# Leaving out the matmuls of ones in a post-norm attention and routed feed-forward kernel

**Profile.** The page is one execution under the profiler, slowest core; times in us unless marked ns, Lnnn a source line. Parts: engine busy times, 40 slices in busy tenths (PEclk is TensorE's granted clock), DMA queues, the critical chain, the costliest instruction groups (busy, mean ns, idle before and its releaser), DMA issues.

```text
span 218.4 us, 3854 instructions; the slowest of 8 cores (215.0 to 218.4 us)
## 1 busy us (share of the span) xinstructions
PE 198.5 (91%) x1478; PEld 142.2 (65%) x1478; DVE 151.7 (69%) x359; ACT 98.1 (45%) x174; POOL 104.8 (48%) x125
## 2 busy tenths in 40 slices
PE   8899999995994997999999999999999995989980
PEld 8788898884773785855555556465555574967860
DVE  0456599759949569889979797978531618866284
ACT  3568064223545022236657576666768640340200
POOL 8344053099579926301618585846332246253500
PEclk9998888888887587557888888888888899699998
DMA  5999800030349984943008900980091100000001
GB/s 129 291 263 338 255 5 0 0 144 20 124 156 227 279 203 99 239 144 148 3 0 186 286 17 0 210 205 5 3 341 43 51 2 3 2 0 0 3 28 70
DMA packets 11507, 24.68 MB, mean 113 GB/s; under 512 B 2768, under 2 KB 2976, under 8 KB 10400
## 3 DMA queue, kind: packets, MB, share of 16 engines
q1 hardware_dynamic: 11488, 24.43, 39.6%
HBM read 19.97 MB, written 4.46 MB: 112 GB/s over the span
## 4 chain that ended last, share of the span: by engine, by line
PE 59%; DVE 19%; issue 8%; POOL 8%; ACT 3%; DMA 2%; SPq 0%; DVEq 0%; POOLq 0%
PE ps L1116 12%; PE ps L1066 11%; PE ps L1102 10%; PE ps L267 6%; PE ps L269 6%; PE ps L268 6%; POOL turn L398 3%; DMA x_raw<-in_xT 2%; POOL parts L419 2%; DVE ps L773 2%; DVE swap L699 2%; DVE swap L697 2%; PE ps L1049 2%; DVE swap L704 2%; DVE turn L696 2%
## 5 line engine op out<-in xcount | busy, mean ns | idle before, releaser
L631 ACT ACTIVATE pt<-ps 128x480 f32<-128x480 f32 (+1 forms) x80 | 44.2, 557 | 27.0 <-PE ps L1102 26.0
L1066 PE MATMUL ps<-khr,qbd 128*128 128x512 f32 (+2 forms) x96 | 41.3, 483 | 2.0 <-DVE mx L775 1.5
L413 POOL TENSOR_SCALAR_AFFINE_SELECT pt<-pt 128x128 f32<-128x128 f32 x64 | 18.1, 310 | 46.1 <-ACT pt L631 46.1
L1102 PE MATMUL ps<-qst,kst 112*128 112x224 bf16 (+7 forms) x256 | 33.8, 251 | 0.0
L773 DVE CUSTOM_DVE_ANT_0 ps<-ps,cmask 128x128 f32<-128x128 f32 (+3 forms) x64 | 30.6, 509 | 4.6 <-PE ps L1066 4.3
L1116 PE MATMUL ps<-pt,vb 128*32 128x32 f32 (+7 forms) x512 | 31.2, 329 | 0.8 <-ACT yts L606 0.5
L775 DVE TENSOR_REDUCE mx<-ps 128x1 f32<-128x512 f32 x32 | 21.8, 689 | 6.6 <-PE ps L1066 6.4
L1066 PEld LDWEIGHTS ps<-khr,qbd 128*128 128x128 f32 x96 | 20.3, 235 | 9.1 <-DVE mx L775 3.5
L1102 PEld LDWEIGHTS ps<-qst,kst 112*128 112x128 bf16 x256 | 16.4, 104 | 13.7 <-ACT pt L631 6.3
L1116 PEld LDWEIGHTS ps<-pt,vb 128*32 128x32 f32 x512 | 11.0, 113 | 14.4 <-issue 10.2
L419 POOL TENSOR_TENSOR parts<-swap,parts 128x1024 bf16<-128x1024 f32 x5 | 12.4, 2493 | 11.3 <-ACT parts L536 11.1
(11 more groups left out here) (167 smaller groups left out, 394.2 us busy)
## 6 DMA issues: line engine op xcount, KB each, us to landing
kst<-k_parts_d SPq DMA_DIRECT2D x24, 256.0 KB, 6.0
k_parts_d<-parts SPq DMA_DIRECT2D x4, 768.0 KB, 5.2
x_raw<-in_xT SPq DMA_DIRECT2D x8, 256.0 KB, 7.1
wbl_raw<-in_B_T SPq DMA_DIRECT2D x2, 1024.0 KB, 7.6
qst<-q_parts_d SPq DMA_DIRECT2D x6, 256.0 KB, 5.0
wk_raw<-in_wkT SPq DMA_DIRECT2D x4, 256.0 KB, 6.8
wq_raw<-in_wqT SPq DMA_DIRECT2D x1, 1024.0 KB, 11.7
cs<-in_cs SPq DMA_DIRECT2D x1, 1024.0 KB, 13.8
```

Of the source, the lines that this page charges most:

```text
L413: gp.affine_select(out=blk, in_=blk, compare_op=ALU.is_ge, fill=0.0, base=SHARE - 1, pattern=[[0, HG], [SHARE, QB]], channel_multiplier=-1 ...
L631: act.activation(dst, src, ACT.Exp, scale=float(HD) ** -0.5).then_inc(S("exp_done"), 1)
L1066: last = pe.matmul(out[:, col:col + nk * P], qbd[g % QBD_BUFS][:, qb].rearrange("p h q -> p (h q)"), khr[:, a, P * k0:P * (k0 + nk)], star ...
L1102: last = pe.matmul(out[:, col:col + WIDTH[kb]], kst[a % 2][0:KX, h, P * kb:P * (kb + 1)], qst[0:KX, h, a, QB * kb:NQ], start=True, stop=True)
```

**Old kernel.**

- time, median of 2 runs: 219.45 us (218.91 to 219.98)
- the profiled execution: 220.13 us, span of its slowest core 218.4 us, spans of the others 215.0 to 216.8 us
- mean granted TensorE clock, slowest core: 0.820
- busy: PE, DVE, POOL, ACT: 198.5, 151.7, 104.8, 98.1 us
- chain that ended last: PE 59%, DVE 19%, issue 8%, POOL 8%, ACT 3%, DMA 2%
- matmuls of ones (L955): 138, 10.7 us busy

**Computes.**

```python
qkv = jnp.einsum('btc,oc->bto', x, w_attn)
...
q = _apply_rope(q, cos, sin); k = _apply_rope(k, cos, sin)
scores = jnp.einsum('bhqd,bhkd->bhqk', q, k) / jnp.sqrt(hd)
scores = jnp.where(causal, scores, -jnp.inf)
y = jnp.einsum('bhqk,bhkd->bhqd', softmax(scores), v)
...
y = y + jnp.einsum('bhqk,xhkd->bhqd', gating[0] * softmax(ascores), av)
attn = jnp.einsum('btc,oc->bto', y, w_proj)
...
x = _layernorm(x + attn)
base_out = jnp.einsum('bsi,oi->bso', x, base_w) + base_b
res_hidden = jnp.einsum('bsi,ri->bsr', x, A)
probs = softmax(jnp.einsum('bsi,ei->bse', x, router_w))
topw, topi = jax.lax.top_k(probs, 2)
...
delta = jnp.einsum('bse,bsr,eor->bso', combine, res_hidden, B)
x = _layernorm(x + base_out + delta * 0.5)
```

**Change tried.** All 138 matmuls of ones are left out: the 80 at the start, the 36 ahead of the first normed tile, and the 12 and 10 around the router. The tile of ones is still set, and TensorE still waits for it first.

```diff
-WARM_UP = 80
-
-WARM = {"x0": 36, "router0": 12, "router1": 10}
+
+WARM = {"x0": 0, "router0": 0, "router1": 0}
...
             pe.wait_ge(S("ones_set"), 1)
-            warm(WARM_UP, YT_AT)
 
             def keys(a, c, halves=range(2)):
```

**Outcome.** Run time went up by 0.76%.

The kernel without the ones takes 220.92 us (median of 24 runs, 218.48 to 225.22) beside 219.28 us for the kernel before (23 runs, 218.30 to 222.13). The ratio is 1.0076 with a 95% interval of 1.0048 to 1.0103, so it is slower by 1.1 to 2.3 us.

A forecast was written before the change was run, and what follows sets the result against it. The prediction took TensorE to bound the kernel at the front. From 219.45 us, +1.1 us at the front and +0.3 us in the tail gave 220.9 us, range 218.7 to 223.0.

The forecast's parts named there:

- the start from rest: Front: without the 80 ones, the first projections pay TensorE's slow start, about 1.7 us.
- the chain has no slack behind the projections: Front: the chain passes from the first projections to DVE at 24.7 us with no slack, so their delay carries on.
- The ones fill a wait for data, so taking them out frees nothing: Front: the 80 ones end at 7.41 us, TensorE idles 0.64 us until xl; removing them gains no time.
- The term for a later fall to 0.81: Front: less work ahead delays the clock's step at 14 us by 3 to 6 us, returning 0.4 to 0.8 us.
- the +0.3 us: Tail: the lower clock may last into base_out, with waits absorbing half or more; +0.3 us, between -0.5 and +1.5.
- Save nothing visible: Tail: after the 36 ones TensorE idles 2.28 us and the clock falls to 0.50 anyway, so they save nothing visible.
- The sum: Whole kernel: front +1.1 us and tail +0.3 us added to 219.45 us, giving 220.9 us.
- The shift of dips to 0.50 in the middle: Middle: a shifted start can move a dip of the clock to 0.50 by about 1 us either way.

**Why the prediction was right, and where its terms were off.**

**The main cause is the start from rest, now paid by the first key projections.** The forecast was that the 80 ones at the front cover TensorE's slow start of about 1.7 us while it waits for data anyway. With all ones left out, the first 8 to 13 distances between projections are 427 ns instead of 227 on all eight cores. Summed as what each of the first 30 distances had over 227 ns, this lost 1.7 to 2.8 us, 2.1 us in the mean; in the kernel before the same sum is 0.1 to 0.2 us. The 1.7 us were read from one core, where 34 ones ran 107 ns apart and the rest 56 ns. On the eight cores of that profile 29 to 57 ones ran so, which is 1.5 to 2.9 us and 2.2 us in the mean: the term was right for its core and too small for the chip.

The first 72 key projections took 17.8 to 18.9 us against 16.2 us on cores that stayed clear of 0.81 throughout them, and 19.2 to 19.5 against 17.6 to 17.8 us on cores that fell to 0.81 near 15 us. With the 80 ones at the start alone left out, the slower core of a pair of neighbouring cores at clock 0.81 went from 215.7 to 217.4 us on one chip and from 216.6 to 218.2 us on another; with all ones out it was 217.6 us on the first of these chips. With the 80 ones kept and only the others left out the ratio was 0.9999 (0.9967 to 1.0031), which leaves the tail at most some 0.7 us. So the loss of 1.6 us of the whole change comes from the front, all of it or most of it. That the chain has no slack behind the projections also held: from the first projection to the end, cores that fell to 0.81 took 210.1 us in the mean instead of 207.9 us (the slowest core of before left aside, which had a longer stretch at 0.50 in the middle).

427 ns for 512 columns is the level of 1.2 GHz, and the later pace is near the other, 2.4 GHz. The profile printed a granted clock of 1.00 meanwhile, but its trace has no clock entry before the pace changes (at 12.85 us on the slowest core), so the pace of the matmuls has to be read there. The Trainium skill, in "TensorE: Matmul & The Clock Gate", Part 1 on the clock gate, states 426.7 ns from start to start at 512 columns for a cold array; the trace agrees with 427.

**"The ones fill a wait for data, so taking them out frees nothing" failed on most cores.** It was read from core 0, where the ones ended at 7.4 us and TensorE then sat idle for 0.64 us. On six of the eight cores the ones ended at 7.7 to 8.5 us, behind the data, and the first projection followed them without idle time, 0.1 to 1.7 us later than x allowed (an estimate from the 0.15 us that lie between DVE's xl and the projection elsewhere). Without the ones three cores started at 6.6 to 6.8 us, whereas none had started before 7.5 us. In the mean over the cores it is 7.6 against 7.9 us, a gain of 0.3 us that the forecast did not have. The slowest cores did not gain it, since their x came late: their first projection started at 8.1 to 8.5 us.

**The term for a later fall to 0.81 was mis-sized.** The forecast was that with less work ahead the clock falls to 0.81 3 to 6 us later and gives back 0.4 to 0.8 us. Among like cores the fall came about 2 us later (16.4 to 16.7 us against 14.2 to 15.1, and 61.4 to 61.6 against 59.0 to 59.3). At 227 against 262 ns per matmul, 2 us give back 2 * (1 - 227/262) = 0.3 us. Larger shifts occurred, from 14 to 61 us and to never, but in both kernels and in turned-round proportions on two chips: they are not shown to be an effect of the change. A fall that comes late also stays late: with all ones kept core 0 was back at 1.00 at 175.1 us, and with all of them out core 1 was still at 0.81 in the tail. The cores that fell near 60 us have a tail of 39.1 us or more in both kernels, against 37.5 us, and this takes back what they saved in the projections (16.2 against 17.7 us in the kernel before).

**In the tail the step was right, the +0.3 us too high at full clock.** The forecast was that the 36 ones do not prevent the stretch at 0.50, that the low clock may last into base_out, and that waits would absorb much of it. With only the ones of the tail left out it did last 6.8 instead of 3.4 us, base_out began just behind POOL's xtl as before, and the tail stayed at 37.4 to 37.7 us. Where the clock was 0.81 in the tail and all ones were out, it took 39.3 to 39.6 instead of 39.1 to 39.2 us. "Save nothing visible" holds for the time, but not for the clock: the stretch doubled.

**The sum** of +1.4 us came out as +1.6 us partly by luck of the terms: the loss of pace was larger than 1.7 us (2.1), the gain of 0.3 us from earlier starts was missing, the later fall gave back 0.3 us and not 0.6, and the tail's +0.3 us was hardly there. That the time itself, 220.9 us, was hit so closely is luck too, as the 219.45 us that it started from was the median of two runs and 23 runs gave 219.28 us. The shift of dips to 0.50 in the middle, put at 1 us, can be 2 us: the slowest core of the profile before spent that much more there than its neighbours, so the slowest cores of the two profiles (218.4 and 219.0 us) differ by less than like cores do.

**What to carry to other kernels.**

Idle time of TensorE ahead of its first real work is worth filling with cheap matmuls: leaving 80 of them out cost 1.6 us of 219. They should end close to the data, and not behind it. Here they ended behind it on six of eight cores, so fewer may do better: with 40 in place of 80 the ratio was 0.9956 (0.9915 to 0.9997), though six of eight cores then started slowly. Which number is best, and whether the fewer pairs of cores at 0.81 in that run come from the ones, is not shown. Ones ahead of a wait that is longer than they are (36 ones, then 2.3 us idle) or beside work that waits for other engines bought no time, though they changed the clock. Read such a wait on all cores, as the data comes at another time on each. Compare cores or executions at the same granted clock before a difference of 1% is explained, since a pair of cores at 0.81 and one that never fell differ by about 10 us in one and the same execution.

**What was not expected of the hardware.**

- The fall to 0.81 goes by pairs of cores (0 and 1, 2 and 3, and so on). In the profile after, cores 0 and 1 fell at 61.6 and 61.4 us, cores 4 and 5 at 16.7 and 16.4 us, the others never, within the same two dies. The Trainium skill, in "TensorE: Matmul & The Clock Gate", Part 1 on the clock gate, has a peak-current limiter take a whole die to 13/16 of the clock and hold it there while the load lasts. The level agrees (0.81). The extent differs here, and so does the end: core 0 of before was granted 1.00 again from 175.1 us on, as its output projection began and TensorE was busy without a gap. The measurement decides.
- Cores that never fell took 77.5 to 78.0 us from the first scores to the last output projection instead of 85 us, and ended 6 to 13 us before the others. As one pair at 0.81 sets the time, this does not show in the metric unless all four pairs escape, as in two executions of the kernel before at 208.69 and 209.24 us.
- The profile prints a granted clock of 1.00 for the time ahead of the first clock entry of the trace, although matmuls of 512 columns started 427 ns apart there and ones of 128 columns 107 ns apart. The entry lies where the pace changes (4.1 to 7.0 us with 80 ones, 10.3 to 13.9 us with none at all).
- After 40 ones two cores kept the full pace over 1.7 and 1.1 us of idle time. Two had been granted it and fell to 0.50 within 0.6 us of the end of 2.6 and 2.8 us of idle time. Four had not been granted it before the projections began, though one of them ran the same ones and the same idle time of 1.1 us as one that kept the pace.
